# Zero-padding the 64-row last chunk of an FP4 down projection to 128 rows in a fused adaLN block

**Profile.** The page is one execution under the profiler, slowest core; times in us unless marked ns, Lnnn a source line. Parts: engine busy times, 40 slices in busy tenths (PEclk is TensorE's granted clock), DMA queues, the critical chain, the costliest instruction groups (busy, mean ns, idle before and its releaser), DMA issues.

```text
span 269.0 us, 4777 instructions; the slowest of 8 cores (265.4 to 269.0 us)
## 1 busy us (share of the span) xinstructions
PE 240.4 (89%) x1482; PEld 211.1 (78%) x1482; DVE 219.4 (82%) x498; ACT 138.5 (51%) x242; POOL 199.2 (74%) x237
## 2 busy tenths in 40 slices
PE   8689988697978998999999999998899779889984
PEld 7664677496667986898999889988899769779863
DVE  2467998965898999989999997998868797897862
ACT  2116466444676777655637865751544344345420
POOL 7324596575997788997699999696698979655561
PEclk9779999959999999999999999999999997999999
DMA  5995000200002000000200002000000002001102
GB/s 131 307 316 198 0 1 0 78 2 2 0 2 79 0 0 2 0 2 2 79 2 0 2 1 78 2 0 1 1 4 0 0 2 78 0 4 39 39 2 78
DMA packets 3488, 10.36 MB, mean 38 GB/s; under 512 B 644, under 2 KB 900, under 8 KB 3208
## 3 DMA queue, kind: packets, MB, share of 16 engines
q1 hardware_dynamic: 3464, 10.06, 11.5%
HBM read 7.96 MB, written 2.10 MB: 37 GB/s over the span
## 4 chain that ended last, share of the span: by engine, by line
PE 29%; issue 12%; POOL 7%; DVE 2%; ACT 1%; POOLq 0%; DVEq 0%; ACTq 0%
PE bank L1285 12%; PE bank L1573 7%; PE bank L1495 2%; PE bank L1425 2%; PE bank L1554 2%; POOL hq_v L661 2%; POOL y_out L680 2%; PE bank L1489 1%; POOL hq L670 1%; POOL h2m L633 1%; PE bank L1517 1%; POOL xq_v L644 1%; PE bank L1525 1%; DVE hq_t L1245 1%; DVE xq_t L1186 0%
## 5 line engine op out<-in xcount | busy, mean ns | idle before, releaser
L1285 PE MATMUL bank<-wgu_hi,tailT_hi 128*128 128x352 f32 x128 | 43.1, 337 | 1.7 <-ACT sg L872 1.3
L1285 PE MATMUL bank<-wgu_lo,tailT_hi 128*128 128x352 f32 x128 | 41.4, 324 | 0.0
L1285 PE MATMUL bank<-wgu_hi,tailT_lo 128*128 128x352 f32 x128 | 41.3, 323 | 0.0
L670 POOL TENSOR_TENSOR hq<-hq_t,hq_ds 128x704 f32<-128x704 f32 (+1 forms) x17 | 23.8, 1400 | 14.3 <-DVE hq_t L1252 14.2
L1285 PEld LDWEIGHTS bank<-wgu_hi,tailT_hi 128*128 128x128 f32 x128 | 24.0, 188 | 4.7 <-issue 2.6
L661 POOL TENSOR_TENSOR hq_v<-hh,hq_r 128x704 f32<-128x704 f32 (+1 forms) x17 | 22.8, 1346 | 6.3 <-DVE hq_r L1238 6.1
L530 POOL TENSOR_TENSOR rstd<-ve,half_neg 128x2 f32<-128x2 f32 (+1 forms) x20 | 18.2, 910 | 10.6 <-DVE ve L915 10.6
L872 ACT ACTIVATE sg<-bank 128x352 f32<-128x352 f32 x32 | 14.8, 461 | 19.2 <-PE bank L1285 19.0
L1285 PEld LDWEIGHTS bank<-wgu_lo,tailT_hi 128*128 128x128 f32 x128 | 24.1, 188 | 0.1
L1285 PEld LDWEIGHTS bank<-wgu_hi,tailT_lo 128*128 128x128 f32 x128 | 24.0, 188 | 0.0
L863 ACT ACTIVATE tailT_hi<-bank 128x512 fp32r<-128x512 f32 (+1 forms) x18 | 9.9, 549 | 24.1 <-PE bank L1525 20.0
(11 more groups left out here) (208 smaller groups left out, 815.0 us busy)
## 6 DMA issues: line engine op xcount, KB each, us to landing
x_in<-in_x SPq DMA_DIRECT2D x4, 512.0 KB, 3.3
out<-y_out SPq DMA_DIRECT2D x7, 256.0 KB, 2.1
gu_x<-in_gate_up_raw SPq DMA_DIRECT2D x2, 512.0 KB, 8.4
qk_w<-in_qk_pack SPq DMA_DIRECT2D x1, 1024.0 KB, 10.3
m_rest<-in_mod_rest SPq DMA_DIRECT2D x1, 1024.0 KB, 14.1
v_w<-in_v_pack SPq DMA_DIRECT2D x1, 768.0 KB, 16.1
dn_x<-in_down_raw SPq DMA_DIRECT2D x1, 704.0 KB, 17.5
m_first<-in_mod_first SPq DMA_DIRECT2D x1, 512.0 KB, 7.3
```

The source lines that it names most:

```text
L670: pool.tensor_tensor(blocks(hq[:, t % 2, c]), blocks(hq_g[:, c]), spread(hq_ds[:, t % 2, 1, g]), ALU.mult).then_inc(S["hq_ready"], 1)
L1285: last = pe.matmul(out_, a, w, start=n == 0, stop=n == len(pairs) - 1)
```

**Timings so far.**

- median of 3 runs: 270.8 us (269.67 to 271.88)
- profiled execution, its own time: 270.94 us
- its span on the slowest core: 269.0 us
- cores' spans: 265.4 to 269.0 us
- granted TensorE clock, core 2: 0.968
- PE / DVE / POOL / ACT busy, whole span: 240.4 / 219.4 / 199.2 / 138.5 us
- PE busy, 0 to 50 and 50 to 100 us: 42.68, 42.48 us
- PE / DVE / POOL busy, 100 to 140 us: 38.93 / 37.63 / 33.77 us
- PE / DVE / POOL busy, 180 to 215 us: 31.53 / 27.84 / 28.18 us
- PE / DVE / POOL busy, 215 to 269 us: 44.98 / 40.03 / 32.66 us

**Task.**

```python
def fp4_linear(x, w):                      # H, I = 256, 704
    xq = fp4_quant_dequant(x)              # blocks of 16 along the last dim
    wq = fp4_quant_dequant(w)
    return jnp.einsum('bsk,nk->bsn', xq, wq)

gate = fp4_linear(x, w_gate)
y = fp4_linear(x, w_up)
h = jax.nn.silu(gate) * y
return fp4_linear(h, w_down)               # contraction over 704
...
h = _layernorm(x, axis=-1) * (1 + cb) + sb
x = x + gb * _L0_ffn_ref(h, L0_ffn_w_gate, L0_ffn_w_up, L0_ffn_w_down)
```

**Change tried.** Chunk 5 takes the last 128 columns of the hidden row (576 to 703) in place of the last 64 (640 to 703). Its first 64 rows then repeat the last 64 of chunk 4, and the weights against them are zeros, which GpSimd writes at the start; the true weights of the chunk lie in partitions 64 to 127. The transposes of the chunk have 128 columns in place of 64, those of the weights too, and its matmuls contract 128 rows.

```diff
-            return [(d_bank[0:DTAIL if j == DC - 1 else P, j % 2 * D:(j % 2 + 1) * D],
-                     [w[0:DTAIL if j == DC - 1 else P, j] for w in wdn])
+            return [(d_bank[P - DTAIL if j == DC - 1 else 0:P, j % 2 * D:(j % 2 + 1) * D],
+                     [w[P - DTAIL if j == DC - 1 else 0:P, j] for w in wdn])
                     for j in range(2 * (unit - DOWN), min(DC, 2 * (unit - DOWN) + 2))]
...
             link(pool.memset(rows[:].bitcast(F32), 0.0))
+            for w in wdn:
+                link(pool.memset(w[0:P - DTAIL, DC - 1].bitcast(F32), 0.0))
...
-                        w, j = dst.shape[0], 2 * (unit - DOWN) + n
+                        j = 2 * (unit - DOWN) + n
                         for k in range(KC):
-                            last = pe.transpose(dst[:, k * P:(k + 1) * P], dn_a[:, k * I + j * P:k * I + j * P + w],
-                                                ident[:])
+                            first = k * I + min(j * P, I - P)
+                            last = pe.transpose(d_bank[:, (j % 2 * KC + k) * P:(j % 2 * KC + k + 1) * P],
+                                                dn_a[:, first:first + P], ident[:])
...
                     for j in range(DH, DC):
-                        w = DTAIL if j == DC - 1 else P
-                        last = pe.transpose(turned_[0:w, (j - DH) * P:(j - DH + 1) * P],
-                                            hq[:, t % 2, j * P:j * P + w], ident[:])
+                        first = min(j * P, I - P)
+                        last = pe.transpose(turned_[:, (j - DH) * P:(j - DH + 1) * P],
+                                            hq[:, t % 2, first:first + P], ident[:])
...
                 for j in range(DH) if h == 0 else range(DH, DC):
-                    rows_ = slice(0, DTAIL if j == DC - 1 else P)
                     parts, k = (hqT, j) if h == 0 else (tailT, j - DH)
-                    pairs += three(parts, wdn, (rows_, t % 2, k), (rows_, j))
+                    pairs += three(parts, wdn, (slice(None), t % 2, k), (slice(None), j))
```

**Estimate beforehand.** TensorE was taken to bound the kernel from 100 to 180 us, with VectorE and GpSimd close behind. Of about 5.1 us it loses, 1.7, 0.6 and 0.5 us show: 270.8 - 2.8 = 268.0 us, range 265.9 to 270.3.

**Outcome.** Change in run time: -1.4%.

The changed kernel takes 266.9 us (median; 264.96 to 268.42) against 270.66 us; the ratio is 0.986, with a 95% interval of 0.982 to 0.990, so 3.8 us less. One of the six runs of the kernel before took 280.57 us, in the slower state that some executions fall into, and the ratio leaves it out. The profiled execution took 266.44 us and its slowest core spans 264.5 us.

A forecast was written before the change was run, and what follows sets the result against it.

The forecast's parts named there:

- A matmul costs the same with 64 rows as with 128: Down products inside a group on TensorE: 276 ns each with 64 rows and 286 with 128.
- The term of the products: Down products on TensorE: both turns between 64-row and 128-row forms vanish, 1.7 and 1.5 us, 3.2 us over 16 tiles.
- The term of the transposes: Transposes on TensorE: the pair with the 64-column one costs 0.12 us more a tile, 1.9 us in 16, which goes.
- The share that shows: Part of TensorE's saving that shortens the kernel: 1.7 us up to 180 us, 0.6 up to 215, 0.5 after.
- Slower by engines falling out of step: Rival: earlier TensorE work gives VectorE or GpSimd new waits of about 0.2 us in each tile, 273.9 us; chance 0.06.
- The memsets of zeros: Two memsets on GpSimd at the start: small, counted as nothing.

**Why the prediction was right, with two terms mis-sized.**

The prediction said 268.0 us, about 2.8 us less, because TensorE bounds the kernel up to 180 us and loses the cost of changing between 64-row and 128-row work. The time is 266.9 us, 3.8 us less, a ratio of 0.986 (0.982 to 0.990). The mechanism was right; that the sum came so near is in part luck, as two terms were wrong in opposite directions and a second effect was not in it.

- **Main cause: the turns between 64-row and 128-row matmuls on TensorE.** Each turn, a change of the row count from one product to the next, delays it by 0.19 us: in the trace of before the starts are 0.21 and 0.22 us apart on the way in and the same on the way out, in the changed kernel 0.12, so 0.38 us a tile. With the products alone widened to 128 rows the ratio was 0.987 (0.979 to 0.995), nearly the whole gain; with six turns a tile in place of two the kernel took 282.6 us. Of the 5.4 us that TensorE gains from 100 us on, the turns give about 3.7, and two shorter waits, told below, 1.7. The Trainium skill says in "TensorEngine Tiling (Array Packing)", Key Properties, that changing the tiling mode drains TensorE; the traces agree with a cost at each change (0.19 us here), though they show starts and not a drain as such, and no run shows that the 64-row products are another tiling mode.
- **"A matmul costs the same with 64 rows as with 128" held.** Inside a group the starts are 0.12 us apart in both forms, so the zero rows cost TensorE nothing.
- **The term of the products was half of what it is.** The prediction took the longer duration of the first product after each turn: 1.7 us on the way in and 1.5 on the way out, 3.2 us in all. Durations of overlapping matmuls hide half of it; two distances between starts are long at each turn, and 16 times 0.38 is 6.1 us. The 1.5 us was also misread. The first products of chunks 0 to 3 still take 0.9 us more than the second ones in the changed kernel (19.1 against 18.2), and in only 6 of the 16 tiles do they follow the 64-row products directly. In the other ten the turn back delays whatever matmul comes next: where products of 512 columns follow, their starts are 0.20 and 0.34 us apart before and 0.12 and 0.23 after.
- **The term of the transposes, 1.9 us, is nothing.** The prediction compared 0.25 us for the pair with the 64-column transpose with 0.13 us for the pair behind it, and held that the difference would go. It stays: in the same stretch of the changed kernel, with 128 columns in every transpose, the first pair still takes 0.25 us and the second 0.14. The second pair is the shorter because the matmul behind it, of another kind, starts 0.03 us after its last transpose. With the wide transposes alone the ratio was 1.000 (0.997 to 1.004). That the two errors nearly cancel is luck: 5.1 us foretold for TensorE, 6.1 us on the rows.
- **The share that shows was too low in one place.** Up to 180 us 1.7 us were foretold and 2.2 us came: VectorE, near its limit, took nothing back. After 215 us 0.5 us were foretold and came. Between 180 and 215 us 0.6 us were foretold and 2.7 us came. The prediction also counted seven, four and five tiles in the stretches up to 180 us, up to 215 us and behind; the trace of before has six, three and seven.
- **The difference there is a second effect that the prediction did not see.** About 1.7 us of it are two waits of TensorE that shrank (the distance between its starts fell from 1.15 to 0.45 us and from 1.38 to 0.37 us, means over the cores). Ahead of these waits VectorE had taken 1.74 and 1.70 us for operations that take 0.68 us when GpSimd's multiplication is not ahead of them. TensorE's earlier products let VectorE's first operation start 0.2 us sooner against GpSimd's (its wait just before fell from 0.63 to 0.44 us), which turned the order round by 0.01 us. In two of the eight cores it did not turn at the first of the two places: VectorE takes 1.92 us and TensorE's starts are still 1.34 us apart there, and these cores gain 3.9 us from 100 us on against 5.9 in the other six. With the turns left in and GpSimd alone made to start second, the ratio was 0.995 (0.991 to 0.999). With six turns a tile VectorE's operation came 0.96 us after GpSimd's of 1.39 us, so that little was left to overlap, and took 0.97 us. The Trainium skill says in "SBUF — State Buffer", Who interferes with whom, that a VectorE instruction with two SBUF inputs and a GpSimd instruction that reads SBUF share a port, and that the one issued second is blocked. The traces agree: the second one is the longer one in both orders, VectorE with 1.74 us against 0.68, GpSimd with 1.93 against 1.39.
- **Slower by engines falling out of step** was the rival. They did change step, but more to the good: the two waits shrank by 1.7 us, and two others after 215 us grew by 0.8 us.
- **The memsets of zeros** take 0.30 us each on GpSimd at the start. The matmul near 100 us starts 0.6 us later than in the profile of before; but with narrow transposes and the same number of memsets it starts 0.1 us later, and of the kernels without any it starts 0.3 us earlier in one and 1.3 us later in another. So the traces show no cost of theirs; where that spread comes from is not shown.

**What to carry to other kernels.**

On TensorE, a remainder chunk with 64 rows cost no more and no less by itself than one with 128 here, but each change of the row count in the stream cost 0.19 us; pad the remainder with zero weights where the surrounding matmuls have 128 rows, or keep the short ones together. Price a matmul by the distance between starts, not by its duration. In a kernel where VectorE and GpSimd are both busy, an earlier TensorE can change which of the two is first at an overlap, worth about 1 us each time here, so look for operations that take far longer than their fellows.

**What was not expected of the hardware.**

A turn shows in two successive steps, not one (0.21 and 0.22 us against 0.12), in both directions, and equally with the 64 rows in partitions 0 to 63 and in 64 to 127. A transpose that loads 64 columns in place of 128 makes no such turn: the pair that it ends takes 0.25 us from start to start with either form (from 202.07 us before, from 197.17 after). Which of VectorE and GpSimd pays at an overlap was decided by some hundredths of a microsecond: VectorE went from 0.68 to 1.74 us as the second one, GpSimd from 1.39 to 1.93.
